# A fused decoder layer: a shorter lead of weight rounding over weight subtraction, and who rounds and who copies the flipped context

## What was changed

The rounding of quarter i now waits for the whole of quarter i-4, and the lists are laid out anew so that it is at most three quarters ahead of the subtraction. The subtraction is one instruction of 128x1024 a quarter instead of two of 128x512. Every fifth quarter (4, 9, ... 29: six of them) is rounded by VectorE itself, and ScalarE passes it over. ScalarE copies both halves of each flipped context. Rounding by ScalarE stands in two gaps of an iteration of the second attention, behind the copies of rT and behind that of ccT; subtraction stands in front of the normalization of y2 (`LOW_EARLY`) and behind it (`LOW_LATE`). The gate's products stand behind the scores on TensorE instead of ahead of the projection. GpSimd's sum of x1 and bias has three buffers instead of two and is made one iteration ahead.

```diff
...
         y1 = sb("y1", [S, D])
         y2 = sb("y2", [S, D])
-        x1b = [sb(f"x1b{u}", [S, D]) for u in range(2)]
+        x1b = [sb(f"x1b{u}", [S, D]) for u in range(3)]
         x2 = [sb(f"x2_{u}", [S, D]) for u in range(2)]
         x1T = sb("x1T", [P, DC, S])
...
             e.sem_inc(s["passed"], 1)
-        HALF = QW // 2
-        PIECES = 2 * 4 * E
+        QUARTERS = 4 * E
         def high(e, q, at, n):
...
             return w_all[:, (i + AHEAD) * QW + at:(i + AHEAD) * QW + at + n]
-        LOW_FIRST = [0, 0, 2, 2, 2, 3, 3, 3, 3]
-        LOW_SECOND = [4] * B + [6, 2]
-        HIGH_FIRST = [0, 1, 1, 1, 2, 1, 2, 2, 2]
-        HIGH_SECOND = [2] * B + [4]
+        def by_vector(i):
+
+            return i % 5 == 4
+
+        def by_scalar_to(i):
+
+            return sum(not by_vector(j) for j in range(i + 1))
+
+        HIGH_FIRST = [0, 1, 1, 1, 1, 2, 1, 1, 3]
+        HIGH_SECOND = [2, 2, 2, 2, 2, 2, 2, 3, 4]
+        LOW_FIRST = [0, 1, 1, 1, 1, 1, 1, 2, 1]
+        LOW_EARLY = [0, 1, 1, 1, 1, 0, 2, 1, 1]
+        LOW_LATE = [4, 1, 2, 0, 1, 2, 0, 1, 1, 1]
         GATE = 512 - B * E
...
                 pool.wait_ge(s["x1_ready"], k + 1)
-                if k >= 2:
-                    pool.wait_ge(s["y2_ready"], k - 1)
+                if k >= 3:
+                    pool.wait_ge(s["y2_ready"], k - 2)
                 if k == 0:
                     pool.wait_ge(s["bx_ready"], 1)
-                pool.tensor_tensor(x1b[k % 2][:, :], x_all[:, k, :], b_x[:, :], ALU.add).then_inc(s["x1b_ready"], 1)
+                pool.tensor_tensor(x1b[k % 3][:, :], x_all[:, k, :], b_x[:, :], ALU.add).then_inc(s["x1b_ready"], 1)
             def load(name, dst, src):
...
             pool.wait_ge(s["b2_zeroed"], 1)
             pool.dma_start(b2_rows[0:3, :], b2_parts.rearrange("n e d -> n (e d)")).then_inc(s["b2_in"], 16)
+            add_bias(0)
             for n in range(B + 1):
-                if n < B:
-                    add_bias(n)
+                if n + 1 < B:
+                    pool.wait_ge(s["sc2_psum"], n + 1)
+                    add_bias(n + 1)
                 if n >= 1:
                     rstd(2, n - 1, S)
...
                 return act.activation(dst, src, ACT.Copy, scale=scale)
-            quarters = iter(range(4 * E))
+            quarters = iter(range(QUARTERS))
             def split_hi(count):
...
                     if i is None:
                         return
+                    if by_vector(i):
+                        continue
                     if i >= AHEAD:
-                        act.wait_ge(s["lo_ready"], 2 * (i - AHEAD) + 1)
+                        act.wait_ge(s["lo_ready"], i - AHEAD + 1)
                     wait_quarter(act, i)
                     copy(high(i // 4, i % 4, 0, QW), raw(i, 0, QW)).then_inc(s["hi_ready"], 1)
...
             def copy_cT(k):
                 act.wait_ge(s["cT_psum"], k + 1)
-                copy(cT[:, 0, :], bank[6][:, 0:SK]).then_inc(s["cT0_ready"], 1)
+                for d in range(DC):
+                    copy(cT[:, d, :], bank[6 + d][:, 0:SK]).then_inc(s["cT_ready"], 1)
             def copy_x2T(k):
...
                     for d in range(DC):
                         act.activation(rT[:, d, :], cols2(0)[:, d, :], ACT.Identity, bias=c_x[:, d:d + 1]).then_inc(s["rT_ready"], 1)
+                    split_hi(1)
                 if n >= 1:
                     act.wait_ge(s["ccT_psum"], n)
                     copy(ccT[:, :, :], cols2(4)).then_inc(s["ccT_ready"], 1)
-                split_hi(HIGH_SECOND[n] // 2)
+                split_hi(1 if n < B else 2)
                 if n < B:
                     act.wait_ge(s["sc2_max"], n + 1)
...
                 if n >= 2:
                     copy_x2T(n - 2)
-                split_hi(HIGH_SECOND[n] - HIGH_SECOND[n] // 2)
+                split_hi(HIGH_SECOND[n] - 2)
             copy_x2T(B - 1)
-            split_hi(4 * E)
+            split_hi(QUARTERS)
...
                                          ALU.subtract, ALU.mult)
-            pieces = iter(range(PIECES))
+            quarters = iter(range(QUARTERS))
             def split_lo(count):
                 for _ in range(count):
-                    i = next(pieces, None)
+                    i = next(quarters, None)
                     if i is None:
                         return
-                    i, h = i // 2, i % 2
-                    dve.wait_ge(s["hi_ready"], i + 1)
                     wait_quarter(dve, i)
                     if i >= AHEAD:
-                        dve.wait_ge(s["lo_ready"], 2 * (i - AHEAD) + 2)
-                    dve.tensor_tensor(low(i // 4, i % 4, h * HALF, HALF), raw(i, h * HALF, HALF),
-                                      high(i // 4, i % 4, h * HALF, HALF), ALU.subtract).then_inc(s["lo_ready"], 1)
+                        dve.wait_ge(s["lo_ready"], i - AHEAD + 1)
+                    if by_vector(i):
+                        if i >= AHEAD:
+                            dve.wait_ge(s["hi_ready"], by_scalar_to(i - AHEAD))
+                        dve.tensor_copy(high(i // 4, i % 4, 0, QW), raw(i, 0, QW)).then_inc(s["hi_vector"], 1)
+                        dve.wait_ge(s["hi_vector"], i + 1 - by_scalar_to(i))
+                    else:
+                        dve.wait_ge(s["hi_ready"], by_scalar_to(i))
+                    dve.tensor_tensor(low(i // 4, i % 4, 0, QW), raw(i, 0, QW),
+                                      high(i // 4, i % 4, 0, QW), ALU.subtract).then_inc(s["lo_ready"], 1)
             def prepare(n):
...
                 link(dve.tensor_tensor(b2_raw[:, :], b2_raw[:, :], mid, ALU.subtract))
                 dve.tensor_copy(low, b2_raw[:, :]).then_inc(s["b2_split"], 1)
-
-            def copy_cT(k):
-                dve.wait_ge(s["cT_psum"], k + 1)
-                dve.tensor_copy(cT[:, 1, :], bank[7][:, 0:SK]).then_inc(s["cT1_ready"], 1)
             dve.wait_ge(s["alibi_ready"], 1)
...
                     ln_merge(1, S, n - 1)
                 prepare(n)
-                if n == B:
-                    copy_cT(0)
                 split_lo(LOW_FIRST[n])
                 if n >= 1:
...
                     dve.tensor_reduce(st[0:S, 2:3], bank[2][0:S, 0:SK], AX.X, ALU.max, negate=True).then_inc(s["sc2_max"], 1)
                 if n == B:
-                    split_lo(LOW_SECOND[n])
+                    split_lo(LOW_EARLY[n])
                 if n >= 1:
                     dve.wait_ge(s["out2_psum"], n)
                     dve.wait_ge(s["pc_inv"], n)
                     dve.wait_ge(s["x1b_ready"], n)
-                    dve.scalar_tensor_tensor(y2[:, :], bank[5][0:S, 0:D], st[0:S, 5:6], x1b[(n - 1) % 2][:, :],
+                    dve.scalar_tensor_tensor(y2[:, :], bank[5][0:S, 0:D], st[0:S, 5:6], x1b[(n - 1) % 3][:, :],
                                              ALU.mult, ALU.add).then_inc(s["y2_ready"], 1)
                     ln_mean(2, y2[:, :], S, n - 1)
                     ln_merge(2, S, n - 1)
-                if n + 1 < B:
-                    copy_cT(n + 1)
+                if n < B:
+                    split_lo(LOW_EARLY[n])
                 if n >= 1:
                     if n >= 3:
...
                         dve.wait_ge(s["x2T_psum"], n - 2)
                     ln_apply(2, x2[(n - 1) % 2][:, :], y2[:, :], S, n - 1).then_inc(s["x2_ready"], 1)
-                if n < B:
-                    split_lo(LOW_SECOND[n])
-            split_lo(LOW_SECOND[B + 1])
+                split_lo(LOW_LATE[n])
+            split_lo(LOW_LATE[B + 1])
...
             need(do(dve.tensor_tensor(row_out[:, :], bank[7][:, 0:COLS], unused, ALU.add)))
-            split_lo(PIECES)
+            split_lo(QUARTERS)
...
                         last = pe.transpose(bank[3][0:SP_, c * S:(c + 1) * S], pc[:, c * SP_:(c + 1) * SP_], ident[0:S, 0:S])
                     last.then_inc(s["pcT_psum"], 1)
-                if n >= 3:
-                    gate(n - 3)
                 if n < B:
                     pe.wait_ge(s["x1T_ready"], n + 1)
...
                 if n < B:
                     pe.wait_ge(s["rT_ready"], DC * (n + 1))
-                    pe.wait_ge(s["cT0_ready"], n + 1)
-                    pe.wait_ge(s["cT1_ready"], n + 1)
+                    pe.wait_ge(s["cT_ready"], DC * (n + 1))
                     for d in range(DC):
                         last = mm(bank[2][0:S, 0:SK], rT[:, d, :], cT[:, d, :], d, DC - 1)
                     last.then_inc(s["sc2_psum"], 1)
+                if n >= 3:
+                    gate(n - 3)
                 if k >= 0:
                     pe.wait_ge(s["ccT_ready"], k + 1)
...
             pe.wait_ge(s["used_ready"], 3)
             pe.wait_ge(s["b2_in"], 16)
-            pe.wait_ge(s["hi_ready"], 4 * E)
-            pe.wait_ge(s["lo_ready"], PIECES)
+            pe.wait_ge(s["hi_ready"], by_scalar_to(QUARTERS - 1))
+            pe.wait_ge(s["hi_vector"], QUARTERS - by_scalar_to(QUARTERS - 1))
+            pe.wait_ge(s["lo_ready"], QUARTERS)
```

(4 more changed lines are left out.)

## What the kernel has to compute

```python
# x: (8, 112, 256), ctx_1024: (8, 375, 256); 8 experts, w1: (8, 256, 1024), w2: (8, 1024, 256)
x = _layernorm(x + _L0_attn_ref(x, W_qk, W_v, alibi_slope))          # causal attention with ALiBi
x = _layernorm(x + _L0_xattn_ref(ctx, ctx, x, Wk, Wv, bv, Wq, bq, Wo, bo))
x = _layernorm(x + _L0_ffn_ref(x, gate_w, gate_b, expert_bias, w1, b1, w2, b2))

def _L0_xattn_ref(k, v, q, Wk, Wv, bv, Wq, bq, Wo, bo):
    kp, vp, qp = k @ Wk.T, v @ Wv.T + bv, q @ Wq.T + bq
    probs = softmax(qp @ kp.T * scale)
    return (probs @ vp) @ Wo.T + bo

def _L0_ffn_ref(x, gate_w, gate_b, expert_bias, w1, b1, w2, b2):
    top_idx = argmax(x @ gate_w.T + gate_b + expert_bias)             # one expert of eight for each row
    return relu(x @ w1[e] + b1[e]) @ w2[e] + b2[e]                    # e = top_idx of the row
```

## Where the time went without the edit

| | before |
|---|---|
| median of 3 runs | 242.87 us (241.22 to 244.84) |
| profiled execution: own time | 241.77 us |
| profiled execution: span | 240.0 us |
| TensorE busy | 188.8 us (79%) |
| VectorE busy | 137.0 us (57%) |
| ScalarE busy | 112.9 us (47%) |
| GpSimd busy | 70.3 us (29%) |
| granted TensorE clock, mean | 0.868 |
| rounding on ScalarE, line 436, 128x1024 | 32 times, 1048 ns each |
| subtraction on VectorE, line 645, 128x512 | 64 times, 709 ns each |

### Its profile

One profiled execution on the slowest core, in us unless ns is written; L12 is line 12 of the kernel. 1 busy time (PEld: TensorE's weight loads), 2 busy tenths in 40 slices (PEclk: granted clock), 3 DMA queues, 4 the chain that ended last, 5 costly groups with the idle time before them and its releaser, 6 DMA issues.

```text
span 240.0 us, 4338 instructions
## 1 busy us (share of the span) xinstructions
PE 188.8 (79%) x1158; PEld 147.0 (61%) x1169; DVE 137.0 (57%) x397; ACT 112.9 (47%) x284; POOL 70.3 (29%) x125
## 2 busy tenths in 40 slices
PE   7998998749496969779684627689999999999900
PEld 7787777538475666557564427247777766666700
DVE  0248568793817354472728579154666667777740
ACT  2465756945535434544532700155555555566400
POOL 3741234250202022020200104301355455545541
PEclk9999799997859788797887555799999999999975
DMA  5999985970353552625240000101001111111100
GB/s 154 301 328 366 215 167 203 364 270 19 101 194 81 197 177 84 196 87 171 53 141 19 4 20 22 32 12 25 22 25 28 44 32 44 30 39 30 22 26 12
DMA packets 17005, 26.13 MB, mean 109 GB/s; under 512 B 1738, under 2 KB 13284, under 8 KB 16992
## 3 DMA queue, kind: packets, MB, share of 16 engines
q1 hardware_dynamic: 14848, 22.74, 31.5%
q0 software_dynamic: 1472, 2.71, 4.1%
q10 hardware_dynamic: 672, 0.52, 0.7%
HBM read 24.12 MB, written 2.37 MB: 110 GB/s over the span
## 4 chain that ended last, share of the span: by engine, by line
PE 49%; DVE 14%; SPq 9%; DMA 8%; issue 7%; ACT 6%; POOL 4%; DVEq 1%; POOLq 0%; ACTq 0%
PE bank L889 20%; DMA w_all<-in_L_ffn_w 8%; PE bank L1116 6%; DVE w_all L645 4%; PE bank L1117 4%; ACT w_all L436 4%; PE bank L1125 3%; PE bank L1138 3%; PE bank L1136 3%; PE bank L1137 3%; PE bank L1118 3%; SPq L267 3%; SPq L278 3%; POOL st L325 2%; DVE st L617 2%
## 5 line engine op out<-in xcount | busy, mean ns | idle before, releaser
L436 ACT ACTIVATE work<-bank 128x224 f32<-128x224 f32 (+3 forms) x66 | 30.0, 456 | 38.2 <-PE bank L901 16.1
L645 DVE TENSOR_TENSOR w_all<-w_all 128x512 bf16<-128x512 f32 x64 | 41.7, 709 | 0.0
L436 ACT ACTIVATE w_all<-w_all 128x1024 f16<-128x1024 f32 x32 | 33.0, 1048 | 16.1 <-DVE w_all L645 16.1
L323 POOL TENSOR_TENSOR st<-st 112x1 f32<-112x1 f32 (+1 forms) x27 | 7.1, 263 | 111.7 <-DVE st L624 111.7
L571 ACT ACTIVATE work<-bank,b1T 128x128 f32<-128x128 f32 x88 | 26.3, 372 | 18.0 <-PE bank L1125 18.0
L889 PE MATMUL bank<-pcT,work 125*128 125x112 f32 x96 | 21.0, 402 | 15.4 <-ACT pcT L436 15.4
L889 PEld LDWEIGHTS bank<-pcT,work 125*128 125x128 f32 x96 | 19.2, 302 | 16.6 <-ACT pcT L436 16.6
L836 DVE CAST work<-work 128x256 f16<-128x256 f32 x44 | 13.5, 306 | 21.8 <-ACT work L571 21.8
L889 PE MATMUL bank<-work 128*112 128x112 f32 (+2 forms) x72 | 20.9, 422 | 4.6 <-DVE work L796 3.5
L1136 PE MATMUL bank<-w_all,work 128*128 x88 | 24.0, 273 | 0.3 <-DVE work L838 0.2
L1138 PE MATMUL bank<-w_all,work 128*128 x88 | 24.0, 273 | 0.0
(11 more groups left out here) (168 smaller groups left out, 345.7 us busy)
## 6 DMA issues: line engine op xcount, KB each, us to landing
w_all<-in_L_ffn_w SPq DMA_DIRECT2D x32, 512.0 KB, 9.6
work<-in_ctx SPq DMA_DIRECT2D x8, 375.0 KB
x_rows<-x SPq DMA_DIRECT2D x8, 112.0 KB, 1.9
work<-in_x SPq DMA_DIRECT2D x1, 448.0 KB, 9.6
work<-in_x SPq DMA_DIRECT2D x1, 336.0 KB, 5.2
wqk_s<-in_L_attn_W_qk ACTq DMA_DIRECT2D x1, 256.0 KB, 3.7
w_all<-in_L_xattn_Wq SPq DMA_DIRECT2D x1, 256.0 KB, 5.7
w_all<-in_L_attn_W_v ACTq DMA_DIRECT2D x1, 256.0 KB, 6.2
```

What stands on the lines that cost most here:

```text
L436: return act.activation(dst, src, ACT.Copy, scale=scale)
L645: dve.tensor_tensor(low(i // 4, i % 4, h * HALF, HALF), raw(i, h * HALF, HALF), high(i // 4, i % 4, h * HALF, HALF), ALU.subtract).then_in ...
```

## Forecast, written ahead of the run

The prediction took the second attention's chain of waits before the pcT copy as the bound: 12.5 us over seven iterations, 2.5 us last, 2.2 us seam, against 1.2 us routing delay with 0.9 us back; about 17 us, so 226 us, range 220 to 233.

## On the chip

The edit saved 12.3% of the run time.

| | before | after |
|---|---|---|
| median | 242.75 us (241.22 to 244.84, 4 runs) | 212.96 us (212.6 to 213.92, 4 runs) |
| profiled execution: own time | 241.77 us | 213.92 us |
| profiled execution: span | 240.0 us | 212.2 us |
| TensorE busy | 188.8 us | 174.9 us |
| VectorE busy | 137.0 us | 133.2 us |

The ratio of after to before is 0.8774, with a 95% interval of 0.8701 to 0.8847. The lower three rows are read from the start times of the y2 instructions and of the first logit instruction. Of 27.8 us of span, 27.1 us went in the second attention, between two points of the same work.

What follows compares the result with a forecast made beforehand.

Steps and rivals of the forecast that it cites:

- The wait of the rounding would go, and pcT be copied 2.3 us sooner: Second attention, each iteration: ScalarE's 1.90 us idle before rounding goes; pcT is copied near 95.7 instead of 97.98, 2.3 us less.
- A net gain of 1.8 us an iteration, 15 us with the last: Second attention: 2.3 us less about 0.5 us, seven times, 12.5 us; the last iteration's 2.73 us wait gives 2.5 us.
- The gate's products would cost 0.5 us behind the scores: Second attention, TensorE: the gate's products (0.56 us), moved behind the scores, cost about 0.5 us an iteration.
- The seam of the two attentions would be 2.2 us shorter: Between the attentions: a 1.9 us subtraction group took 3.64 us, said to wait for a rounding; 2.2 us gained.
- Two quarters of splitting behind the last normalization would delay routing by 1.2 us, and fewer behind routing give 0.9 us back: After the last normalization: 3.3 us replaces 1.28 us, routing 1.2 us later; two quarters instead of three behind routing return 0.9 us.
- The rival, that whole-quarter subtractions get into the way of the maximum (244 us): Second attention: subtractions across the scores' maximum and ScalarE's longer chain keep iterations as long, routing late; 244 us (within 2% 0.05).

## Looking back

### Why the prediction missed: right on the wait, wrong on the clock and on the seam

**The main cause.** In the kernel before, ScalarE's rounding of a weight quarter stood ahead of its copy of pcT and waited 1.90 us in each iteration of the second attention for a subtraction that VectorE did only behind the normalization. TensorE idled 1.76 us for that and then ran at the lower clock. With nothing changed but one quarter less of rounding ahead, the kernel took 218.27 us where the kernel before took 241.78 us beside it, and an iteration 6.86 us instead of 10.5 us. That is about 23.5 us of the 29.8 us of the whole change.

**The wait of the rounding would go, and pcT be copied 2.3 us sooner: right.** In the changed kernel the copy of pcT ends 2.5 us after y2 has started (89.38 against 86.91), in the kernel before 5.05 us (97.98 against 92.93): 2.6 us sooner. Shortening the lead is not the only remedy: with the full lead kept and the rounding only put behind the copies of rT, the kernel took 217.96 us with the same intervals of 6.86 us. It is a matter of what may wait ahead of pcT.

**A net gain of 1.8 us an iteration, 15 us with the last: the step that failed.** It was 3.9 us in the first six intervals (64.06 to 40.44 us in all) and 4.3 us in the last (10.25 to 5.94 us). The sum kept the 5.39 us of TensorE's products that follow pcT at the length that they had in the trace of the kernel before, though that trace gives the iteration a mean clock of 0.84. Those products were slow because of the gap that the change removes. With the waits untouched and the gap filled with sixteen idle transposes, the twelve products with pcT took 1.59 us instead of 2.66 us, an iteration 8.87 us instead of 10.52 us, and the kernel 232.86 us. So about 1.65 us of an iteration hung on the clock and 2.0 us on the wait (8.87 us down to the 6.86 us with the shorter lead), and the forecast had only the second. Over seven intervals TensorE's busy time fell by 13.4 us for the same work; the forecast had nothing for that. The profiled spans differ by 27.8 us, 10.8 us more than the 17 us forecast: these 13.4 us, less mainly two gains that did not come, 1.8 us in the iteration ahead of the first y2 (7.90 us from the first maximum to that y2 in both kernels) and about 1.9 us of the 2.2 us at the seam. TensorE's idle time in the seven intervals fell by 14.5 us where the forecast has 13.3 us for them. The medians differ by 29.8 us; where the 2.0 us more come from stays open.

**The gate's products would cost 0.5 us behind the scores: right.** From the start of the twelve products to the next y2 it takes 4.14 us in the changed kernel (89.44 to 93.58) and 3.76 us in the kernel before with its gap filled (95.29 to 99.05), with the clock at 1.00 in both: about 0.4 us. Whether the new place is better than the old one was not shown. Where the gate stayed ahead of the projection and only the lead was shorter, the interval was 6.86 us, in the changed kernel 6.6 to 7.0 us in four of the five intervals between the second y2 and the seventh; the fifth, 7.59 us, holds the wait of 0.70 us for a load of the context. No run moved the gate alone. Both context copies on ScalarE fitted in: TensorE's wait for pcT is 0.33 us.

**The seam of the two attentions would be 2.2 us shorter: wrong.** It stayed almost as it was: from y1 of the last sequence (its sum with the input at the end of the first attention) to the first maximum of the second it took 5.19 us instead of 5.52 us. The group of three subtractions that took 3.64 us was not waiting for a rounding. One of the three lasted 2439 ns beside two of about 680 ns, while GpSimd issued a load and made two sums, and in the changed kernel the normalization that then stood there was stretched from 0.41 to 2.10 us in its place. With the load issued later it took 0.81 us. So GpSimd's instructions beside it are the likely cause; which of them holds VectorE up was not taken apart. A wait shows as a gap; a group's total hides that one instruction was long, and its minimum, median and maximum would have told it.

**Two quarters of splitting behind the last normalization would delay routing by 1.2 us, and fewer behind routing give 0.9 us back: right in kind.** From the last y2 to the logits it took 5.64 us instead of 4.82 us, 0.8 us more; from the logits to TensorE's first flip for the experts 11.07 us instead of 11.72 us, 0.65 us less, and then it was the gathered rows that TensorE waited for, as forecast.

**The rival, that whole-quarter subtractions get into the way of the maximum (244 us), did not come up.** In the iteration from 86.91 us VectorE even sat idle for 0.35 us in front of the maximum. The lists do matter in another way: with the shorter lead and the old lists, six half subtractions ahead of the last y2 made the last interval 8.72 us; with them moved it was 5.30 us, and the kernel 215.6 us (ratio 0.885) instead of 218.27 us (ratio 0.908). In the kernel before they cost nothing, as VectorE waited 1.44 us for TensorE behind them; they would have come to bind once the wait for pcT was gone. The forecast did not have this term; part of the 4.3 us of the last interval depends on it. What of the remainder is owed to the conversions on VectorE, the whole-quarter subtractions and the third buffer was not separated.

### What to carry to other kernels

Where a pipeline's iteration has an idle gap on TensorE and a granted clock below 1.00 behind it, price the gap twice: its own length, and the products behind it at the length that the same products have in a stretch at 1.00. A cheap test for the second part is to fill the gap with dummy transposes and leave the waits alone. Work that fills gaps on an in-order engine should wait only for things finished an iteration earlier, or stand behind the copy that the bound engine is waiting for; either one is enough.

### What the runs showed of the hardware that was not expected

TensorE's clock fell after a gap of only 1.76 us, with a wait of 0.50 us shortly ahead of it (the mean was 0.71 to 0.84 in all seven intervals): a stretch of 2.83 us with 1.07 us of work was followed by 3.97 us at a mean of 0.57. With that gap filled, or down to 0.33 us, the iterations in the middle stayed at 1.00. Sixteen transposes of no use in each iteration made the kernel 3.5% faster.

VectorE and GpSimd hold each other up. In the changed kernel the first of GpSimd's two small steps for the reciprocal root lasts 1.14 us beside a subtraction of 1.23 us, where it takes 0.19 us alone:

```profile
61.34 1.23 DVE L664 TENSOR_TENSOR w_all<-w_all 128x1024 bf16<-128x1024 f32 x1
61.47 1.14 POOL L331 TENSOR_TENSOR st<-st 112x1 f32<-112x1 f32 x1 [1.46 <-DVE st L638]
...
88.27 0.19 POOL L331 TENSOR_TENSOR st<-st 112x1 f32<-112x1 f32 x1 [1.85 <-DVE st L638]
```

The Trainium skill, in the page "SBUF — State Buffer", section "Who interferes with whom", says that a VectorE instruction with two SBUF inputs contends with a GpSimd instruction that reads SBUF, and that the ports that the two engines share are an exclusive lock. These rows agree: the step on GpSimd, begun 0.13 us later, ended 0.04 us behind the subtraction. The other way round, VectorE's normalization (one SBUF input) lasted 2.10 us instead of 0.41 us beside a load's issue and two sums on GpSimd, and 0.81 us beside the sums alone. Beside a single sum, in the kernel before, it lasted 0.71 us (at 95.24).
